# Two batches' units in turn, paired output products and C.B products by fours in a bidirectional state-space layer

## The edit

Units now alternate between two neighbouring batches (unit n is of batch 2*(n//6) + n%2, block pair (n%6)//2). The output products are made for two units at once, one of each batch, whose outputs go to different halves of the PSUM partitions, five units after the exponents. C.B products are made for four units at a time into one bank, after the exponents of the first of them. `gram` has six buffers instead of three, and the arena that holds it grows from 29696 to 31232 columns. Two pieces of other work (`squares`, `gate`) and one split of B move to other places among the units.

```diff
-        gram = at(3, HALF)
+        gram = at(6, HALF)
+
+        def m_unit(n):
+            return 2 * (n // 6) + n % 2, (n % 6) // 2
...
-                for n in range(3 * B + 2):
+                for n in range(3 * B + 4):
                     if n < 3 * B:
-                        b, (st_, tt_) = n // 3, blocks[n % 3]
+                        b, part = m_unit(n)
+                        st_, tt_ = blocks[part]
...
-                        if n % 3 == 0:
-
-                            if b < G:
-                                pe.wait_ge(s["M B split"], G * d + b + 1)
-                            if b >= 2:
-                                pe.wait_ge(s["M gram"], 3 * B * d + 3 * (b - 1))
-                            for i, (sk, tq) in enumerate(blocks):
-                                mm = nc.tensor.matmul(ps[:, 4 + b % 2, i * P:(i + 1) * P], bz[:, g, j, sk * P:(sk + 1) * P],
-                                                      cpj[:, j, tq * P:(tq + 1) * P], start=(i == 0), stop=(i == 2))
-                            mm.then_inc(s["M CB"], 1)
...
-                    if n >= 2:
-
-                        m = n - 2
...
+                        if n % 4 == 0:
+
+                            if n < 8:
+                                pe.wait_ge(s["M B split"], G * d + (2 if n == 0 else 4))
+                            if n >= 8:
+                                pe.wait_ge(s["M gram"], 3 * B * d + n - 4)
+                            for i in range(4):
+                                one, piece = m_unit(n + i)
+                                sk, tq = blocks[piece]
+                                mm = nc.tensor.matmul(ps[:, 4 + n // 4 % 2, i * P:(i + 1) * P],
+                                                      bz[:, one % G, one // G, sk * P:(sk + 1) * P],
+                                                      cpj[:, one // G, tq * P:(tq + 1) * P], start=(i == 0), stop=(i == 3))
+                            mm.then_inc(s["M CB"], 1)
+                    if n >= 5 and n % 2 == 1:
+
+                        m = n - 5
...
-                        pe.wait_ge(s["M gram"], 3 * B * d + m + 1)
-                        c0 = (g // 2) * T + tt_ * P
-                        y = [ps[E2 * (g % 2) + C * pair:E2 * (g % 2) + C * (pair + 1), 6 + j % 2, c0:c0 + P] for pair in range(2)]
+                        pe.wait_ge(s["M gram"], 3 * B * d + m + 2)
+                        c0 = (b % G // 2) * T + tt_ * P
                         for i in range(2):
-                            for pair in range(2):
-                                h = 2 * pair + i
-                                mm = nc.tensor.matmul(y[pair], xdt[:, j * TT + st_, g, h, :], gram[:, m % 3, h * P:(h + 1) * P],
-                                                      start=(first and i == 0), stop=(last and i == 1))
-                        mm.then_inc(s["M products"], 1)
+                            for one in range(2):
+                                g = (b + one) % G
+                                for pair in range(2):
+                                    h = 2 * pair + i
+                                    rows = slice(E2 * one + C * pair, E2 * one + C * (pair + 1))
+                                    mm = nc.tensor.matmul(ps[rows, 6 + j % 2, c0:c0 + P], xdt[:, j * TT + st_, g, h, :],
+                                                          gram[:, (m + one) % 6, h * P:(h + 1) * P],
+                                                          start=(first and i == 0), stop=(last and i == 1))
+                                if i == 1:
+                                    mm.then_inc(s["M products"], 1)
...
-                    if n % 12 == 6 and n > 12:
+                    if n % 12 == 8 and n > 12:
                         squares(d, n // 12 - 1)
...
-                    if count >= 3:
-                        dve.wait_ge(s["M products"], count - 2)
-                    nc.vector.tensor_tensor(gram[:, n % 3, :].rearrange("p (h t) -> p h t", h=HEADS),
+                    if count >= 6:
+                        dve.wait_ge(s["M products"], count - 5)
+                    nc.vector.tensor_tensor(gram[:, n % 6, :].rearrange("p (h t) -> p h t", h=HEADS),
                                             decay[:, n % 3, :].rearrange("p (h t) -> p h t", h=HEADS),
-                                            ps[:, 4 + b % 2, (n % 3) * P:(n % 3 + 1) * P].unsqueeze(1).to_broadcast([P, HEADS, P]),
+                                            ps[:, 4 + n // 4 % 2, (n % 4) * P:(n % 4 + 1) * P].unsqueeze(1).to_broadcast([P, HEADS, P]),
                                             ALU.mult).then_inc(s["M gram"], 1)
                     if n == 0:
                         split_b(2)
-                    if n == 3:
+                    if n == 1:
                         split_b(3)
-                    if n % 12 == 3 and n > 12:
+                    if n % 12 == 6 and n > 12:
                         gate(dve, link, d, n // 12 - 1)
```

More of the change, by code:

```diff
@@ L39 @@
 NB, NOPS, HID = 33, 19, 128
-ARENA = 29696
+ARENA = 31232
 STATES = B * (T + 1)
@@ L743, in _ @@
+                    if n >= 5 and n % 2 == 1:
+                        m = n - 5
+                        b, part = m_unit(m)
+                        st_, tt_ = blocks[part]
+                        j = b // G
+                        first = part == (0 if tt_ == 0 else 1 + d)
+                        last = part == (d if tt_ == 0 else 2)
                         if m % 12 == 0 and 4 * d + j >= 2:
                             pe.wait_ge(s["M y"], 4 * d + j - 1)
-                        pe.wait_ge(s["M gram"], 3 * B * d + m + 1)
@@ L1268, in _ @@
                 for n in range(3 * B):
-                    b, count = n // 3, 3 * B * d + n
-                    dve.wait_ge(s["M CB"], B * d + b + 1)
+                    count = 3 * B * d + n
+                    dve.wait_ge(s["M CB"], 3 * B // 4 * d + n // 4 + 1)
                     dve.wait_ge(s["M decay"], count + 1)
-                    if count >= 3:
-                        dve.wait_ge(s["M products"], count - 2)
-                    nc.vector.tensor_tensor(gram[:, n % 3, :].rearrange("p (h t) -> p h t", h=HEADS),
+                    if count >= 6:
+                        dve.wait_ge(s["M products"], count - 5)
+                    nc.vector.tensor_tensor(gram[:, n % 6, :].rearrange("p (h t) -> p h t", h=HEADS),
                                             decay[:, n % 3, :].rearrange("p (h t) -> p h t", h=HEADS),
-                                            ps[:, 4 + b % 2, (n % 3) * P:(n % 3 + 1) * P].unsqueeze(1).to_broadcast([P, HEADS, P]),
+                                            ps[:, 4 + n // 4 % 2, (n % 4) * P:(n % 4 + 1) * P].unsqueeze(1).to_broadcast([P, HEADS, P]),
                                             ALU.mult).then_inc(s["M gram"], 1)
```

## What the kernel has to compute

```python
def _mamba3(x, in_proj, conv_w, conv_b, A_log, dt_bias, D, norm_w, out_proj):
    ...
    y = _ssd(xh, dt, A, Bm, Cm) + xh * D[None, None, :, None]
    yg = y.reshape(b, l, D_INNER) * jax.nn.silu(z)
    yn = yg * jax.lax.rsqrt(jnp.mean(yg * yg, -1, keepdims=True) + EPS) * norm_w
    return yn @ out_proj
h_f = _mamba3(x, fwd_...)
h_b = _mamba3(x[:, ::-1, :], bwd_...)[:, ::-1, :]
return h_f + h_b
```

## The kernel as it stood

| | before |
|---|---|
| time, median of 3 | 769.33 us |
| the profiled execution's own time / its span | 767.55 us / 765.8 us |
| TensorE busy | 558.1 us (73%) |
| VectorE busy | 340.4 us (44%) |
| ScalarE busy | 336.1 us (44%) |
| mean granted clock of TensorE | 0.856 |

### Its profile

The page is one execution under the profiler, slowest core; times in us unless marked ns, Lnnn a source line. Parts: engine busy times, 40 slices in busy tenths (PEclk is TensorE's granted clock), DMA queues, the critical chain, the costliest instruction groups (busy, mean ns, idle before and its releaser), DMA issues. The chain is left out here.

```text
span 765.8 us, 10994 instructions
## 1 busy us (share of the span) xinstructions
PE 558.1 (73%) x4080; PEld 317.5 (41%) x4081; DVE 340.4 (44%) x734; ACT 336.1 (44%) x1095; POOL 0.2 (0%) x4
## 2 busy tenths in 40 slices
PE   6655555567878999986566666666899989995463
PEld 5222222235546666664333333342455435552321
DVE  2171000048757888875100000026787447776232
ACT  2233333336737777771333333334544564442121
POOL 0000000000000000000000000000000000000000
PEclk9999999999997999998555555557999999997577
DMA  4000000000000000000000000004000000000000
GB/s 168 1 1 1 1 1 0 1 0 1 2 0 1 2 1 2 2 1 1 0 1 1 0 1 1 0 1 110 2 1 1 1 1 1 2 1 0 8 5 27
DMA packets 4954, 6.73 MB, mean 9 GB/s; under 512 B 1186, under 2 KB 4642, under 8 KB 4772
## 3 DMA queue, kind: packets, MB, share of 16 engines
q1 hardware_dynamic: 4900, 6.01, 2.5%
HBM read 3.38 MB, written 0.52 MB: 5 GB/s over the span
## 5 line engine op out<-in xcount | busy, mean ns | idle before, releaser
L310 PE MATMUL ps<-arena,wsb 16*16 16x16 f32 (+1 forms) x1024 | 130.9, 206 | 111.9 <-ACT arena L328 111.8
L328 ACT ACTIVATE arena<-ps 16x16 f32<-16x16 f32 (+1 forms) x512 | 96.3, 188 | 190.1 <-PE ps L310 190.1
L310 PEld LDWEIGHTS ps<-arena,wsb 16*16 16x16 f32 (+1 forms) x1024 | 76.1, 118 | 195.2 <-ACT arena L328 186.9
L334 DVE TENSOR_TENSOR X<-X,ps 128x128 f32<-128x128 f32 x16 | 4.6, 288 | 201.2 <-PE ps L293 201.2
L972 ACT ACTIVATE arena<-ps 128x512 f32<-128x512 f32 x96 | 56.6, 597 | 62.0 <-PE ps L733 60.7
L1274 DVE TENSOR_TENSOR arena<-arena,ps 128x512 f32<-128x512 f32 x96 | 64.0, 685 | 40.7 <-ACT arena L972 24.3
L751 PE MATMUL ps<-arena 128*32 128x128 f32 x768 | 60.3, 279 | 7.3 <-DVE arena L1274 7.3
L896 ACT ACTIVATE arena<-ps,arena 128x128 f32<-128x128 f32 (+1 forms) x128 | 52.4, 418 | 27.8 <-DVE arena L1147 27.7
L751 PEld LDWEIGHTS ps<-arena 128*32 128x32 f32 x768 | 34.8, 109 | 41.9 <-DVE arena L1274 22.6
L1146 DVE TENSOR_REDUCE arena<-ps 128x2 f32<-128x512 f32 (+1 forms) x48 | 33.0, 688 | 16.5 <-PE ps L576 9.1
L593 PE MATMUL ps<-wsb,arena 128*128 128x128 f32 x192 | 30.8, 284 | 9.9 <-DVE arena L1155 9.9
(11 more groups left out here) (231 smaller groups left out, 805.0 us busy)
## 6 DMA issues: line engine op xcount, KB each, us to landing
arena<-xn SPq DMA_DIRECT2D x16, 128.0 KB, 2.5
wsb<-weights SPq DMA_DIRECT2D x1, 1916.5 KB, 8.9
wsb<-weights SPq DMA_DIRECT2D x1, 549.5 KB, 4.8
X<-x SPq DMA_DIRECT2D x1, 512.0 KB, 4.0
out<-X SPq DMA_DIRECT2D x1, 512.0 KB, 3.0
csb<-consts SPq DMA_DIRECT2D x1, 160.0 KB, 8.8
arena<-w SPq DMA_DIRECT2D x2, 64.0 KB
arena<-b SPq DMA_DIRECT2D x4, 0.5 KB
```

The source lines that it names most:

```text
L310: nc.tensor.matmul(step_columns(k, rows, r), w_state, states[0:rows, :, :, t].rearrange("p g j -> p (g j)"), start=False, stop=True, skip_ ...
L328: nc.scalar.activation(states[0:rows, :, :, t + 1].rearrange("p g j -> p (g j)"), step_columns(t // STEP_BANK, rows, t % STEP_BANK), func) ...
```

## On the chip

The edit saved 3.6% of the run time.

| | before | after |
|---|---|---|
| time, median of 4 | 769.25 us (765.61 to 771.42) | 741.07 us (738.9 to 742.2) |
| ratio, 95% interval | | 0.9635 (0.9592 to 0.9678) |
| span of the profiled execution | 765.8 us | 740.4 us |
| TensorE busy | 558.1 us | 526.8 us |
| VectorE busy | 340.4 us | 337.7 us |

A forecast was written before the change was run, and what follows sets the result against it. TensorE was taken to bound both direction loops, with VectorE coming level after the change. 96 x (1.28 - 1.04) = 23 us, less about 2 us, gave 21 us saved and 748 us, range 740 to 758.

The forecast's parts named there:

- TensorE bounds both loops, and the products of two units would take the time of one: Both direction loops: TensorE is the limit at 1.28 us a unit; two units' output products take 0.56 us, saving 0.28 a unit.
- A switch between products and exponents costs about 0.1 us, so pairs save 0.05 us a unit: Exponents in the loops: two in a row save one weight switch per pair, estimated 0.1 of the lone exponent's 0.32 us.
- 0.95 was forecast: TensorE's need in the changed loops: about 0.95 us a unit, with the C.B products staying the same work.
- VectorE then comes level, and a unit takes 1.03 to 1.05 us: VectorE in the loops: busy 1.01 and 0.87 us a unit, extra work in bursts, so 1.03 to 1.05 us expected.
- the forecast sum, 96 x 1.04 + 2: Both loops: 96 units at 1.04 us instead of 1.28, 23 us less, with about 2 us lost again.
- The loops before take 96 x 1.28 = 123 us: Both loops before the change: three units take 3.84 us on TensorE without a wait, so ninety-six units make 123 us.
- The lag and the longer drain cost 2 us: Ends of the two direction loops: later first products and a longer drain take about 2 us off the saving.
- taking up part of VectorE's bursts: Loops: six gram buffers and the lag of five absorb part, not all, of VectorE's bursts of extra work; no size given.
- The four-group overlap might fail, for 771 us: Output products: second column groups don't overlap, still 0.56 us a unit, lag only adds fill and drain; within 0.3% had 0.04.

## Afterwards

### Why the prediction came out near, and where its sum was off

The main cause of the gain is that the output products of two units, one of each of two neighbouring batches, run side by side in four column groups of TensorE's array (a column group is 32 of its 128 columns), where one unit fills only two. It needs the products to lag further behind the exponents, five units instead of two, to pay in full. The kernel went from 769.25 to 741.07 us, ratio 0.9635 (0.9592 to 0.9678); 748 us was forecast, with a range of 740 to 758, so the result lies near the fast edge of the range.

- **TensorE bounds both loops, and the products of two units would take the time of one.** Right, but for some waits: before the change TensorE was busy 61.4 of 63.1 us in the forward loop and 61.8 of 67.5 in the backward one. Eight product instructions of one unit took 0.56 us before; 16 of two units take 0.58 us in the changed kernel. With each unit's products behind an exponent of its own, and all else of the change kept, they took 0.56 us a unit again, the two loops 121.3 us instead of 101.8, and the kernel 760.61 us, 19.5 us more than the changed one. With both units side by side but aimed at the same two column groups the 16 took 1.00 us and the loops 114.3 us. So 12.5 of the 19.5 us come from the four column groups, and the other 7.0 from the products standing together (one execution each). The Trainium skill, "TensorEngine Tiling (Array Packing)", under Key Properties, says that tiles operate independently, with weights and matmuls in parallel; the traces agree, with four instructions under way in a window that had two before.
- **A switch between products and exponents costs about 0.1 us, so pairs save 0.05 us a unit.** It agrees with the rows: in the kernel before, a lone exponent holds TensorE for 0.32 us after products, one that follows the mask 0.22:

```profile
585.25 0.22 PE ps L733
```

TensorE was busy 90.3 us in the two changed loops, 0.94 us a unit, where 0.95 was forecast. The same section of that page of the Trainium skill says that a change of tiling mode drains the engine. The trace shows the 0.1 us more at such a change, and not what it is spent on.
- **VectorE then comes level, and a unit takes 1.03 to 1.05 us.** Nearly right. In a stretch of the forward loop VectorE is busy 19.83 of 20 us; over that loop it is busy 43.55 us and TensorE 44.67 us of 48.8, and a unit takes 1.02 us. The backward loop takes 53.1 us, 1.11 us a unit, because of four bursts of 2.6 us on VectorE that rescale the forward outputs; with these moved behind the loop it took 48.0 us. The mean of both loops is 1.06 us a unit. Together they took 101.8 us, and the forecast sum, 96 x 1.04 + 2, is the same 101.8; that is luck, as the 2 us were for a cost that did not come and the backward loop took more than was forecast.
- **The loops before take 96 x 1.28 = 123 us.** This is the term of the sum that was mis-sized: measured, they took 130.6 us. The round of 3.84 us for the three units of a batch was read in a stretch without waits and multiplied. It gives TensorE's work rightly (busy 123.2 us in the two loops) and leaves out the 7.4 us in which TensorE stood; the product line of the page before has 7.3 us of waits for the gram product. So the saving was forecast as 21 us where the loops saved 28.8.
- **The lag and the longer drain cost 2 us.** Wrong in sign. With the lag of five and six gram buffers alone, on the kernel before, the time fell to 762.16 us (ratio 0.9884, interval 0.985 to 0.9917), and the loops from 130.6 to 123.3 us, close to 96 x 1.28. What the lag took away was TensorE standing behind VectorE: its waits for the gram product went from 7.3 us to 0.0.
- **What the prediction did not price: the two parts need each other.** It named the lag and the buffers as taking up part of VectorE's bursts, and gave that no number. With the pairs kept and the lag cut to three units the kernel took 760.06 us. Alone, the lag takes 7.3 us off the loops and the pairs with the short lag 11.8; together they take off 28.8, 9.7 us more than the sum. With the shorter TensorE work, a gate of 1.4 us on VectorE between two gram products becomes a wait of TensorE (1.01 us at one place of that kernel's trace; such waits are 26.4 us over that trace, 7.5 us with the lag of five). A small part of the 9.7 us can be the clock, as 3.4 us of that kernel's backward loop ran at the lower granted level.
- **The four-group overlap might fail, for 771 us.** It did not fail, and the price would have been lower than named: with the pair split up, so that nothing overlaps beyond one unit, the kernel took 760.61 us, since the lag pays for itself.

What is left open: C.B by fours was not tried by itself. Together with the alternation of batches it came to 2.0 us in the loops (123.3 with the lag alone, 121.3 with the pair split up), one trace each; which of the two it comes from is not shown.

### What to carry to other kernels

Where small products fill only some of the column groups, put products for the other groups right beside them, between the same two full-width matmuls; the order among them did not matter here, the output partitions did. When this makes the bounding engine faster, lengthen the distance to the engine that feeds it in the same change: here either part alone gave about a third of the gain. How long a lag is enough depends on the bursts of other work on the feeding engine; with the pairs only three and five units were tried. And take the time of a loop from its edges, not from a clean round times the number of rounds.

### What the runs showed of the hardware that was not expected

The order of issue inside a block of products made no difference. With all eight instructions of one unit (two column groups) ahead of all eight of the other (the other two groups), four were under way within 0.06 us of the start of a block, the block took 0.59 us against 0.58, and the kernel 741.45 us against 741.07. The instruction that closes the first unit, eighth in the program, started as the fourteenth of 16. With two groups only, never more than two were seen at a block's start, and 16 instructions took 1.00 us. So work for an idle column group started ahead of earlier work for a busy one; the runs show this for blocks of 16 and no further.
